# Reordered VectorE copies and low parts, and later weight splits on GpSimd, in a mixture-of-experts kernel

### What does this kernel compute?

```python
var = jnp.mean(x * x, axis=-1, keepdims=True)
xn = rms_w * (x * jax.lax.rsqrt(var + EPS))
gate = xn @ wg_W + wg_b + (genre_embed @ gg_W + gg_b)
gate_w = jax.nn.softmax(gate, axis=-1)
topk_w, topk_i = jax.lax.top_k(gate_w, 2)
cw = jnp.sum(jax.nn.one_hot(topk_i, E, dtype=x.dtype) * topk_w[..., None], axis=-2)
h1 = jax.nn.relu(jnp.einsum('bsh,ehm->bsem', x, W1) + b1)      # 128 -> 256
h2 = jax.nn.relu(jnp.einsum('bsem,emn->bsen', h1, W2) + b2)    # 256 -> 256
out_e = jnp.einsum('bsen,enh->bseh', h2, W3) + b3              # 256 -> 128
mixed = jnp.einsum('bseh,bse->bsh', out_e, cw)
# then: y = fp8(mixed / s_in) @ fp8(kernel / s_k) * (s_in * s_k), bf16, + bias; out = x + y
```

### What was edited?

GpSimd waits for the mixing weights ahead of its first split of expert 2 and takes that split ahead of the third layer of expert 1; at its end the fp8 kernel's quotient comes ahead of the diagonals. VectorE copies the genre columns and the first half of the logits ahead of the second half's sums of squares, takes the low part of h2 of unit 0 ahead of the second choice, and does two later pieces (the copy of the transposed weights, the fp8 kernel's rounding) at other places in its list. TensorE waits for each half of the logits by itself, and transposes the mixing weights behind layer 3 of unit 1.

```diff
--- before.py
+++ after.py
@@ -369,8 +369,11 @@
             low_part(0, 1)
             low_part(1, 1)
             low_part(2, 0)
+
+            pool.wait_ge(cw_ready, 1)
+            split(*SPLITS[0])
             split(2, 1)
-            for l, e in SPLITS:
+            for l, e in SPLITS[1:]:
                 split(l, e)
 
 
@@ -389,6 +392,11 @@
             link(pool.tensor_tensor(inv_err[:, :], inv_err[:, :], inv[:, :], ALU.mult))
             pool.tensor_tensor(inv_lo[:, :], inv_rest[:, :], inv_err[:, :], ALU.add).then_inc(scales_ready, 1)
             pool.tensor_tensor(s_both[:, :], scales[:, 0:1], scales[:, 1:2], ALU.mult).then_inc(scales_ready, 1)
+            pool.wait_ge(scales_ready, 1)
+            pool.wait_ge(kernel_loaded, 16)
+            link(pool.tensor_scalar(k_a[:, :], k_raw[:, :], inv_lo[:, 1:2], None, ALU.mult))
+            link(pool.tensor_scalar(k_v[:, :], k_raw[:, :], inv_hi[:, 1:2].bitcast(F32), None, ALU.mult))
+            pool.tensor_tensor(k_v[:, :], k_v[:, :], k_a[:, :], ALU.add).then_inc(k_v_ready, 1)
 
             link(pool.tensor_copy(inv_left[:, 0:1], inv_hi[:, 0:1].bitcast(F32)))
             for i in range(DIAGONALS):
@@ -399,11 +407,6 @@
                 if i == 0:
                     pool.wait_ge(scales_ready, 1)
                     link(pool.tensor_tensor(inv_left[:, 1:2], inv_left[:, 1:2], inv_lo[:, 0:1], ALU.add))
-            pool.wait_ge(scales_ready, 1)
-            pool.wait_ge(kernel_loaded, 16)
-            link(pool.tensor_scalar(k_a[:, :], k_raw[:, :], inv_lo[:, 1:2], None, ALU.mult))
-            link(pool.tensor_scalar(k_v[:, :], k_raw[:, :], inv_hi[:, 1:2].bitcast(F32), None, ALU.mult))
-            pool.tensor_tensor(k_v[:, :], k_v[:, :], k_a[:, :], ALU.add).then_inc(k_v_ready, 1)
 
         @block.scalar
         def _(act):
@@ -571,20 +574,21 @@
             dve.tensor_tensor(wg_lo, wg_scaled[:, :], wg_hi.bitcast(F32), ALU.subtract).then_inc(wg_split, 1)
             x_low(1)
 
-            dve.wait_ge(x_sq_ready, 1)
-            link(dve.reduce_sum(sum_sq[:, HT:T], x_sq[:, HT:T, :], AX.X))
-            dve.tensor_scalar(var_eps[:, :], sum_sq[:, :], 1.0 / H, EPS, ALU.mult, ALU.add).then_inc(var_ready, 1)
-
-            for h in range(2):
-                dve.wait_ge(logitsT_ps, h + 1)
-                dve.tensor_copy(logitsT[:, h * N:(h + 1) * N], y[h][0:2 * E, :]).then_inc(logitsT_ready, 1)
-
             dve.wait_ge(consts_ready, 2)
             dve.wait_ge(genre_loaded, 64)
             for b in range(B):
                 dve.tensor_copy(genre_lhs[0:G, b * PB:(b + 1) * PB], condT[:, b:b + 1].to_broadcast([G, PB]))\
                     .then_inc(genre_lhs_ready, 1)
 
+            def logits_from_ps(h):
+                dve.wait_ge(logitsT_ps, h + 1)
+                dve.tensor_copy(logitsT[:, h * N:(h + 1) * N], y[h][0:2 * E, :]).then_inc(logitsT_ready, 1)
+
+            logits_from_ps(0)
+            dve.wait_ge(x_sq_ready, 1)
+            link(dve.reduce_sum(sum_sq[:, HT:T], x_sq[:, HT:T, :], AX.X))
+            dve.tensor_scalar(var_eps[:, :], sum_sq[:, :], 1.0 / H, EPS, ALU.mult, ALU.add).then_inc(var_ready, 1)
+            logits_from_ps(1)
             h1_low(0)
 
             dve.wait_ge(scales_loaded, 32)
@@ -617,11 +621,11 @@
             link(dve.scalar_tensor_tensor(rest[:, :, :], chosen1[:, :, :], -3.0e38, logits[:, :, :], ALU.mult, ALU.add))
             link(dve.reduce_max(second[:, :], rest[:, :, :], AX.X))
             h1_low(1)
+            h2_low(0)
             choose(rest, second, chosen2)
             link(dve.tensor_tensor(chosen1[:, :, :], chosen1[:, :, :], chosen2[:, :, :], ALU.add))
             dve.wait_ge(prob_ready, 1)
             link(dve.reduce_sum(prob_sum[:, :], prob[:, :, :], AX.X))
-            h2_low(0)
             h1_low(2)
             dve.tensor_tensor(chosen1[:, :, :], prob[:, :, :], chosen1[:, :, :], ALU.mult)
             link(dve.reciprocal(prob_inv[:, :], prob_sum[:, :]))
@@ -629,8 +633,6 @@
                 .then_inc(cw_ready, 1)
 
             h2_low(1)
-            dve.wait_ge(cwT_ps, 1)
-            dve.tensor_copy(cwT[:, :], misc[0][0:E * T, 0:P]).then_inc(cwT_ready, 1)
 
             def quotient(a, v_lo, v, c):
                 return dve.scalar_tensor_tensor(v, a, inv_hi[:, c:c + 1].bitcast(F32), v_lo, ALU.mult, ALU.add)
@@ -655,24 +657,12 @@
                     dve.wait_ge(qs_ready, 1)
                     dve.tensor_tensor(cond_q[:, 0, :], q_s[:, 0, :], q_r[:, 0, :], ALU.subtract).then_inc(cond_q_ready, 1)
                 h1_low(s + 1)
+                if s == 2:
+                    dve.wait_ge(cwT_ps, 1)
+                    dve.tensor_copy(cwT[:, :], misc[0][0:E * T, 0:P]).then_inc(cwT_ready, 1)
                 units = MIXES.get(s, [s - 2] if s != FIRST_END + 2 else [])
                 for r in units:
                     mix(r)
-                if s == FIRST_END + 1:
-                    dve.wait_ge(k_v_ready, 1)
-                    dve.tensor_scalar(k_nan[:, :], k_v[:, :], BF16_OVERFLOW, None, ALU.mult).then_inc(k_chain, 1)
-                    exponent(k_v[:, :], k_m[:, :]).then_inc(k_chain, 1)
-
-                    dve.wait_ge(k_chain, 1)
-                    dve.tensor_scalar(k_nan[:, :], k_nan[:, :], 0.0, None, ALU.mult).then_inc(k_chain, 1)
-                    dve.wait_ge(k_chain, 2)
-                    rounder(k_m[:, :], k_r[:, :]).then_inc(k_chain, 1)
-                    dve.wait_ge(k_chain, 4)
-                    dve.tensor_tensor(k_s[:, :], k_v[:, :], k_r[:, :], ALU.add).then_inc(k_chain, 1)
-                    dve.wait_ge(k_chain, 5)
-                    dve.tensor_tensor(k_a[:, :], k_s[:, :], k_r[:, :], ALU.subtract).then_inc(k_chain, 1)
-                    dve.wait_ge(k_chain, 6)
-                    dve.tensor_tensor(k_q[:, :], k_a[:, :], k_nan[:, :], ALU.add).then_inc(k_q_ready, 1)
                 if s == FIRST_END + 2:
 
                     dve.wait_ge(scales_ready, 1)
@@ -690,6 +680,21 @@
                 if s != FIRST_END + 3:
                     for r in units:
                         add(r)
+                if s == FIRST_END + 1:
+                    dve.wait_ge(k_v_ready, 1)
+                    dve.tensor_scalar(k_nan[:, :], k_v[:, :], BF16_OVERFLOW, None, ALU.mult).then_inc(k_chain, 1)
+                    exponent(k_v[:, :], k_m[:, :]).then_inc(k_chain, 1)
+
+                    dve.wait_ge(k_chain, 1)
+                    dve.tensor_scalar(k_nan[:, :], k_nan[:, :], 0.0, None, ALU.mult).then_inc(k_chain, 1)
+                    dve.wait_ge(k_chain, 2)
+                    rounder(k_m[:, :], k_r[:, :]).then_inc(k_chain, 1)
+                    dve.wait_ge(k_chain, 4)
+                    dve.tensor_tensor(k_s[:, :], k_v[:, :], k_r[:, :], ALU.add).then_inc(k_chain, 1)
+                    dve.wait_ge(k_chain, 5)
+                    dve.tensor_tensor(k_a[:, :], k_s[:, :], k_r[:, :], ALU.subtract).then_inc(k_chain, 1)
+                    dve.wait_ge(k_chain, 6)
+                    dve.tensor_tensor(k_q[:, :], k_a[:, :], k_nan[:, :], ALU.add).then_inc(k_q_ready, 1)
 
             def last_low(m):
 
@@ -875,8 +880,9 @@
 
             pe.wait_ge(genre_lhs_ready, 2)
             pe.matmul(misc[1][:, 0:E], genre_lhs[:, :], genre_rhs[:, :], start=True, stop=True).then_inc(gate_bias_ps, 1)
-            pe.wait_ge(logitsT_ready, 2)
             for c in range(T):
+                if c % HT == 0:
+                    pe.wait_ge(logitsT_ready, c // HT + 1)
                 last = pe.transpose(misc[0][:, c * 2 * E:(c + 1) * 2 * E], logitsT[:, c * P:(c + 1) * P], ident[0:2 * E, 0:2 * E])
             last.then_inc(logits_ps, 1)
             pe.wait_ge(bias_cols_ready, 1)
@@ -906,14 +912,14 @@
                 if s == 2:
                     layer3(0)
                 layer2(s)
+                if s == 3:
+                    pe.wait_ge(cwT_ready, 1)
+                layer3(s - 1)
                 if s == 2:
 
                     pe.wait_ge(cw_ready, 1)
                     pe.transpose(misc[0][0:E * T, 0:P], cw[:, :, :].rearrange("p e t -> p (e t)"), ident[:, :])\
                         .then_inc(cwT_ps, 1)
-                if s == 3:
-                    pe.wait_ge(cwT_ready, 1)
-                layer3(s - 1)
 
 
             s = U - 1
```

### Where does the old version spend its time?

How to read it: one execution, slowest core, us unless ns; L and a number is a source line. 1 busy time by engine, 2 the same in 40 slices (tenths; PEclk the granted TensorE clock), 3 DMA queues, 4 the chain that set the end, 5 groups by cost and what they waited for, 6 DMA issues and landing times.

```text
span 109.2 us, 1449 instructions
## 1 busy us (share of the span) xinstructions
PE 100.0 (92%) x448; PEld 77.7 (71%) x448; DVE 87.1 (80%) x133; ACT 82.8 (76%) x113; POOL 67.0 (61%) x91
## 2 busy tenths in 40 slices
PE   5998999699999999999999999999999999996530
PEld 2555887477888888888887888787888778785310
DVE  1699999997554648889999976666999998689891
ACT  4379789967888888888888888888889999681140
POOL 6939659999996999999999988899000000000000
PEclk9999999999999999999999999999999999999996
DMA  1678302300599957306930000000000000200002
GB/s 68 195 205 204 129 0 63 129 6 12 127 325 322 374 154 250 112 25 174 325 131 0 0 0 0 0 0 0 6 0 0 0 0 20 76 0 0 0 0 96
DMA packets 8534, 9.64 MB, mean 88 GB/s; under 512 B 1640, under 2 KB 7120, under 8 KB 8528
## 3 DMA queue, kind: packets, MB, share of 16 engines
q1 hardware_dynamic: 8256, 9.43, 27.4%
q10 hardware_dynamic: 144, 0.13, 0.3%
q0 software_dynamic: 128, 0.00, 0.1%
HBM read 9.01 MB, written 0.56 MB: 88 GB/s over the span
## 4 chain that ended last, share of the span: by engine, by line
PE 77%; DVE 18%; issue 2%; ACT 1%; DVEq 0%
PE z L819 12%; PE z L820 12%; PE z L818 12%; PE z L803 5%; PE z L804 5%; PE z L807 5%; PE y L853 4%; PE y L855 3%; PE y L854 3%; PE misc L853 3%; PE misc L855 3%; PE misc L854 3%; PE z L788 3%; DVE h_lo L522 2%; DVE h_lo L528 1%
## 5 line engine op out<-in xcount | busy, mean ns | idle before, releaser
L341 POOL TENSOR_TENSOR w_lo<-w_raw,w_hi 128x256 fp32r<-128x256 f32 (+1 forms) x23 | 31.9, 1387 | 5.5 <-ACT w_hi L413 4.0
L522 DVE TENSOR_TENSOR h_lo<-h,h_hi 128x1024 fp32r<-128x1024 f32 x16 | 20.9, 1309 | 8.1 <-ACT h_hi L423 8.0
L430 ACT ACTIVATE h<-z,bias_cols 128x512 f32<-128x512 f32 x30 | 20.2, 679 | 6.6 <-PE z L820 6.0
L528 DVE TENSOR_TENSOR h_lo<-h,h_hi 128x1024 fp32r<-128x1024 f32 x15 | 20.5, 1369 | 5.5 <-ACT h_hi L438 5.5
L420 ACT ACTIVATE h<-z,bias_cols 128x512 f32<-128x512 f32 x32 | 20.8, 685 | 3.9 <-PE z L807 3.8
L820 PE MATMUL z<-h_lo,w_hi 128*128 128x512 f32 x56 | 22.2, 397 | 0.0
L819 PE MATMUL z<-h_hi,w_lo 128*128 128x512 f32 x56 | 22.2, 397 | 0.0
L818 PE MATMUL z<-h_hi,w_hi 128*128 128x512 f32 x56 | 22.2, 396 | 0.0
L423 ACT ACTIVATE h_hi<-h 128x1024 fp32r<-128x1024 f32 x16 | 17.0, 1062 | 0.5
L351 POOL CAST w_hi<-w_raw 128x256 fp32r<-128x256 f32 (+1 forms) x19 | 16.1, 845 | 1.0 <-DMA w_raw<-in_L_cond_W_dram 1.0
L438 ACT ACTIVATE h_hi<-h 128x1024 fp32r<-128x1024 f32 x15 | 15.9, 1061 | 0.4
(11 more groups left out here) (171 smaller groups left out, 156.2 us busy)
## 6 DMA issues: line engine op xcount, KB each, us to landing
cw_bc<-cw_rows SPq DMA_DIRECT2D x8, 512.0 KB, 5.5
w_raw<-in_L_cond_W_dram SPq DMA_DIRECT2D x8, 256.0 KB, 3.2
w_raw<-in_L_cond_W_dram SPq DMA_DIRECT2D x15, 128.0 KB, 3.1
x_tok<-in_x_dram SPq DMA_DIRECT2D x2, 256.0 KB, 3.2
out_dram<-x_tok SPq DMA_DIRECT2D x1, 256.0 KB, 2.0
out_dram<-x_tok SPq DMA_DIRECT2D x2, 128.0 KB, 1.7
w_raw<-in_L_cond_W_dram ACTq DMA_DIRECT2D x1, 128.0 KB, 3.2
bias_rows<-in_L_cond_b_dram SPq DMA_DIRECT2D x2, 8.0 KB
```

What stands on the lines that cost most here:

```text
L341: pool.tensor_tensor(w_lo[l][:, e % SLOTS, :, :], w_raw[l][:, e % 2, :, :], w_hi[l][:, e % SLOTS, :, :].bitcast(F32), ALU.subtract).then_i ...
L430: act.activation(h2[:, slot, m, :], z2[m][:, :], ACT.Relu, bias=bias_col(2, e, m)).then_inc(h2_ready, 1)
L522: dve.tensor_tensor(h1_lo[:, slot, :, :], h1[:, slot, :, :], h1_hi[:, slot, :, :].bitcast(F32), ALU.subtract).then_inc(h1_lo_ready, 1)
L528: dve.tensor_tensor(h2_lo[:, slot, :, :], h2[:, slot, :, :], h2_hi[:, slot, :, :].bitcast(F32), ALU.subtract).then_inc(h2_lo_ready, 1)
```

### How fast was the old version?

| What | Value |
|---|---|
| median of three runs (lowest to highest) | 111.08 us (110.93 to 111.12) |
| the profiled execution's own time / its span | 111.05 us / 109.2 us |
| granted TensorE clock | 0.992 |
| TensorE matmuls busy | 100.0 us (92%) |
| VectorE busy | 87.1 us (80%) |
| ScalarE busy | 82.8 us (76%) |
| GpSimd busy | 67.0 us (61%) |
| chain that ended last: TensorE / VectorE | 77% / 18% |

### What did the forecast say?

TensorE was taken to bound the kernel, so only closing its waits of 0.9 and 0.5 us pays. Layer2's earlier start (0.5 to 0.9 us) and part of the 0.5 us together counted 0.8 us: 110.3 us, range 109.6 to 111.0.

### Faster or slower?

The edit saved 1.0% of the run time.

| Kernel | Median | Runs | Lowest to highest |
|---|---|---|---|
| before | 111.06 us | 5 | 110.93 to 111.12 us |
| changed | 109.79 us | 5 | 109.51 to 110.55 us |

The ratio is 0.990, with a 95% interval of 0.9875 to 0.992: 1.27 us less. The runs of the changed kernel spread over 1.0 us, those of before over 0.2 us. The traced execution of the changed kernel is its longest (110.55 us), so its span of 108.7 us, 0.5 us under that of before, shows less than the median gained.

What follows compares the result with a forecast made beforehand.

Steps and rivals of the forecast that it cites:

- the wait of 0.9 us ahead of the first layer3: TensorE waits for h2's low part; moved ahead of the second choice, it starts near 16.7, not 19.17, closing the wait.
- layer2 of unit 2 would start 0.5 to 0.9 us earlier: With GpSimd idle, the second choice goes faster, so the next low part of h1, which limits layer2, comes earlier.
- the early genre columns: Moved ahead, they close most of TensorE's 0.5 us wait; logits copies and the chain behind pass on only some.
- the splits hold: GpSimd runs some 4.7 us later; the tightest split, layer 1 of expert 7, had 6.9 us slack, leaving 1 to 2.
- the slower case that was named: First two splits compete with VectorE, later ones lose 1.3 us; delay passes slack by 0.9 us: 111.9 us; slower 0.11.

### Why was the prediction right and wrong?

Main cause. Most of the gain of 1.27 us in the first comparison comes from GpSimd's pause, its wait for the mixing weights. With the early copies undone (VectorE's genre columns and logits copies back in their old places), the kernel took 110.22 us with the pause and 111.27 us without it, a difference of 1.05 us, and the latter is no faster than the kernel before (111.19 us beside it). While GpSimd waits, VectorE's second choice of experts takes 1.50 instead of 2.5 to 2.7 us, so that TensorE waits less, or not at all, for the low parts of h2 and h1 that stand near it in VectorE's list.

- That the wait of 0.9 us ahead of the first layer3 goes: right. That it goes because the low part of h2 moves ahead of the choice: mis-weighted. With the early copies undone, the pause kept and the low part back behind the choice, the wait was 0.2 us and the kernel 0.19 us slower (110.41 against 110.22 us). With the early copies undone, the low part ahead and no pause, the wait only moved to the next layer2 (1.0 us, 111.27 us). The low part also started at 17.40 us and not near 16.7, as the low part of h1 ahead of it had become 0.79 us later.
- That layer2 of unit 2 would start 0.5 to 0.9 us earlier, thanks to the quicker choice: right in mechanism, slightly small. It started 0.96 us earlier (21.39 against 22.35).
- That the early genre columns would close most of a wait of 0.5 us and pass on a part: the step that failed. In the traced run of the first comparison the first layer2 started 0.47 us earlier, but a new wait of 0.36 us for the low part of h1 of unit 1 took most of it back: with the early copies, one of VectorE's gate operations met a low part of weights on GpSimd (0.82 instead of 0.22 us). Without them that low part started at 15.49 instead of 16.26 us, and the new wait was not there. The medians with and without the early copies, 109.79 and 110.22 us, would leave them 0.4 us, but these come from different comparisons, so that this is their worth was not shown. And the forecast took the copies for harmless. They are in a race: in a later comparison, where VectorE began on x 0.19 us later, the same changed kernel took 112.46 us against 111.19 us of before. There the genre columns met GpSimd's low part of the weights and took 1.31 instead of 0.28 us, and behind them GpSimd's power took 3.11 instead of 1.68 us, for a reason that stays open. Without the early copies the kernel took 110.22 us although x came later still (4.26 us).
- That the splits hold, with 1 to 2 us left: right. The tightest ended 1.2 us ahead of its use. In the slower case that was named, the first two splits would take 4.2 instead of 2.4 us; they did take 4.1, but GpSimd made that up, and the tightest split ended only 4.8 us later than before. (That case's own sum, 0.9 us more than 111.08, gives 112.0 us and not 111.9.) The slower case that did come, through the early copies, was not named.
- Not mentioned in the forecast: the fp8 kernel's quotient, moved ahead on GpSimd, and its rounding, moved back on VectorE. With the pause alone in the kernel before, without these moves, TensorE waited 1.6 us for the low part of h2 behind that rounding, and the lowest time was 112.53 us. In the changed kernel that wait is gone; some 0.25 us are lost ahead of the fp8 product of the first half, which the sum did not hold either. Which of the moves does either was not tried.
- The total: 0.8 us forecast, 1.27 us measured in the first comparison (0.9 to 1.4 us by its interval). The total held the time because the pause gave about 1 us; its split over the parts did not hold, and in the later comparison the sign was the other way.

The Trainium skill, "SBUF — State Buffer", section "Who interferes with whom", says that a VectorE instruction with two SBUF inputs contends with a GpSimd instruction that reads SBUF. It says of VectorE in its two-port modes that whoever issues first gets the shared pair of ports for the whole instruction, and that the other blocks. The traces agree: VectorE's product of ties and order, which has two inputs, took 0.78 us beside a split, ending behind it, and 0.22 us without one, and who came first by 0.1 us decided whether the genre columns took 0.28 or 1.31 us. Whether the copy of the genre columns ran in a two-port mode, no trace shows.

### What carries over to other kernels?

A chain of small VectorE operations that stands on the path of TensorE is worth trying with GpSimd silent beside it: one semaphore wait that holds GpSimd's bulk work back paid 1.05 us here, where the order of the chain paid 0.2. What the pause delays has to be followed to the end of GpSimd's list; here a short chain at that end had been moved too. And a gain that depends on being 0.15 us ahead of another engine is worth checking in a second comparison, or with its input late, before it is counted.

### What was unexpected of the hardware?

- The landing of x differed by up to half a microsecond between the traced executions (VectorE started on it at 3.77 to 4.29 us). The changed kernel took 109.79 us where the traced start was 3.77 and 112.46 us where it was 3.96; the traces tie this to the collision of the genre columns with GpSimd and to the longer power behind it.
- GpSimd's power of 128x8 elements took 1.68 us in six traces and 3.11 us in three. In the three, GpSimd had been idle for 1.69 us or more ahead of it, in the six for 0.89 us at most. The low part of h1 beside it does not explain this, as it started 0.36 us behind the power in a trace of either kind. The cause stays open.
- TensorE's granted clock was 0.50 from 102 to 105 us in the traced run of the changed kernel, which is its level of 1.2 GHz, and 1.00 (2.4 GHz) from 102 to 107 us in that of before; ahead of this both runs had waited 1.94 us. In that stretch the last six quotient products took 1.49 instead of 0.82 us, and the lead of 0.7 us at the first of the quotient products (101.43 against 102.12 us) was gone at the product behind them (103.87 against 103.83). Shorter waits for VectorE behind that (0.15 instead of 1.0 us) left a lead of 0.5 us at the end of the span.
